# Splitting the last scan units by channel chunk, gating in place, loading half a weight block ahead, and refilling the route block of a ViT tower kernel

## The chip, the cores and the metric

One Trainium2 chip, all 8 cores, one program; each core computes 8 of 64 images and writes its own rows. The metric is the device time of one execution, that of the slowest core, in microseconds (us). A profiled execution also gives the span of each core, from its first to its last instruction.

## The reference, cut to what matters

```python
h = tok(x)                       # 16x16 patches of 64 images -> 36 tokens of 192, quantised with one scale for all images
u, z = split(h @ in_w.T)         # for each of two directions, forward and backward: 384 channels = 3 chunks of 128
u = silu(conv4(u)); dt, B, C = split(u @ xproj_w.T); dt = softplus(dt @ dt_w.T + dt_b)
hst = hst * exp(dt * A) + (dt * u) * B       # 16 states for each channel, along the 36 tokens
y = sum_n hst[n] * C[n] + u * D
y = (y * silu(z)) @ out_w.T ; h = layernorm(h + h + [fwd, bwd] @ proj_w.T + proj_b)
d = softmax(logits over tokens); c = softmax(logits over slots)          # soft mixture of 64 experts, one slot each
ys = gelu(einsum(xn, d) @ w1 + b1) @ w2 + b2 ; out = layernorm(h + einsum(ys, c))
```

## The kernel before

The program is four blocks, one after the other; at the end of each block every engine waits for every other. Each core has 288 tokens (8 images of 36). The expert weights, 32 pairs of experts, go through SBUF once on every core: a pair is a first half (`w1`) and a second half (`w2`) of 1152 KB each, 2304 columns of f32 on 128 partitions. There are 11 slots for pairs (7 `early_slots`, 1 `middle_slot`, 3 `late_slots`) and a twelfth for a first half (`w1_slot`). All weight loads are issued by SyncE (SP), in one order, through `load_w1` (its DMA is line 151) and `load_w2` (line 156).

**Patch block.** Tokens, quantisation, first layernorm.

**Mixer block** (`mixer_stage`, L476). A unit is one state of one direction for all 3 chunks, 864 columns; 32 units, u = 0 to 31, of which 0 to 15 are the forward direction. For each unit VectorE (DVE) multiplies `dtu` by the row of B (`state_in`, L951) into PSUM and scans (`scan`, L965) into one of four `flow` buffers; GpSimd (POOL) multiplies that by the row of C (`z`, L843); TensorE (PE) adds it to y in PSUM with the identity (`add_y`, L600). PE also spreads the rows of B and C over 128 partitions (L580, L588), ScalarE (ACT) keeps the row of C (`keep_c`, L771) and makes the decays (`decay`, L763). The last unit's product with C is done by DVE in three chunks (L994); then come `gate` (L975, y times silu(z), by halves of 432 columns, written over `u`) and the output products (`out_product`, L620): 12 of each direction, those of the backward direction all after the last gate, and the last three of the forward one after the last `add_y`. `row_stats` (L115) ends the block.

The three late slots lie on buffers of this block, so of their weights only one first half (pair 8, on `dt0`, `dtu0`, `gate0`) is loaded inside the block, once both forward gates are done. SP's first loads in the route block are that pair's second half, pair 9 and the first half of pair 10.

**Route block** (`route_stage`, L1028). Layernorm, logits, both softmaxes; d is turned by PE, multiplied by two masks over all four token blocks on DVE (L1109), and PE makes the expert inputs (L1168, L1170, `xs_made`). DVE and ACT then lay the first two pairs of them into `xs` (L1014, L1023), and PE turns c (L1175). SP's load of the second half of pair 10 waits for `xs_made`.

**Expert block** (`expert_stage`, L1182). DVE and ACT lay the other 30 pairs, ACT keeps the turned c (L1345) and loads the table of Gelu. PE goes through 16 groups of two pairs: `up` (L1236, 24 matmuls of first halves), `share` (L1250), `turn` (L1258), for the group before `down` (L1282, 48 matmuls of second halves) and `join` (L1290). SP loads a first half when the `up` of the pair 12 earlier is done and a second half when the `down` of the pair 11 earlier is. In the last groups `hold_clock` (L146) gives PE transposes that nobody reads. The second halves of pairs 30 and 31 come as four pieces (L1214).

Of the kernel before, what the change touches and what calls it, by code (L numbers as in the profile page):

```python
# [153 lines left out]
def load_w2(engine, mem, w, pair, loaded):  # L154
    slot = pair % SLOTS
    engine.dma_start(mem.w2_slots[slot], w["experts"][pair][:, W1_COLS:]).then_inc(loaded.w2[slot], 16)  # L156

# [314 lines left out]
PE_LAZY = {3: (2,), 5: (3, 4), 6: (5,), 12: (6, 7), 13: (8,)}  # L472
SKIP_UNITS = {8: (0, 0), 10: (0, 1), NS + 4: (1, 0), NS + 6: (1, 1)}


def mixer_stage(nc, mem, w, loaded):  # L476

    with ExitStack() as stack:
        (made, act_freed, ve_freed, lazy_made, lazy_freed, conv_started, conv_done, tap_chain, silu_done, xd_kept, high_kept, split_ready,
         split_chain, exp_done, one_made, err_done, less_error, logged, sized, dt0_ready, dt1_ready, dtu0_ready, dtu1_ready, skip_ready,  # L480
         b_made, c_made, c_kept, decayed, in_made, scanned, z_made, last_z_made, y_added, y_whole, zeroed, gate1_ready, gated, out_made,
# [4 lines left out]
                "b_made c_made c_kept decayed in_made scanned z_made last_z y_added y_whole zeroed gate1 gated out_made "  # L486
# [18 lines left out]
        def images(tile):  # L505
            return tile.rearrange("p (b t) -> p b t", t=M)

# [20 lines left out]
        with nc.Block() as block:  # L528
            @block.sync
            def _(sp):  # L530
# [9 lines left out]
                load_w1(sp, mem, w, EARLY + MIDDLE, loaded)  # L540

            @block.tensor
            def _(pe):
# [39 lines left out]
                def spread_c(u):  # L583

                    d, n = divmod(u, NS)
                    if u >= 1:
                        pe.wait_ge(c_kept, u)
                    nc.tensor.matmul(bank(mem, C_BANK, T), mem.pick[:, NS + n:NS + n + 1].broadcast_to([SPLIT, 128]), mem.split[d],  # L588
                                     start=True, stop=True).then_inc(c_made, 1)

                def add_y(u):

                    d, n = divmod(u, NS)
                    if u < UNITS - 1:
                        pe.wait_ge(z_made, u + 1)
                    for a in range(2):
                        if u == UNITS - 1:

                            pe.wait_ge(last_z_made, CH - 1 + a)
                        last = nc.tensor.matmul(bank(mem, Y_BANK[d] + a, HALF), mem.ident, half(mem.flow[u % FLOWS], a), start=n == 0, stop=n == NS - 1)  # L600
# [4 lines left out]

                def add_skip(d, a):

                    pe.wait_ge(skip_ready, d * CH + CH - 1 + a)
                    nc.tensor.matmul(bank(mem, Y_BANK[d] + a, HALF), mem.ident, half(mem.gated[d], a), start=False, stop=False)
# [7 lines left out]
                def out_product(d, c, i):  # L617

                    pe.wait_ge(gated, 2 * d + (1 if c == 0 else 2))
# [22 lines left out]
                for u in range(UNITS):  # L642
                    if u + 1 < UNITS:
                        spread_b(u + 1)
                        spread_c(u + 1)
# [917 lines left out]
```

## Time and profile before

| | us |
|---|---|
| median of 3 runs (lowest, highest) | 373.76 (372.80, 375.52) |
| the profiled execution's own time | 372.91 |
| span of its slowest core (core 2) | 371.1 |
| spans of the 8 cores | 365.7 to 371.1 |
| PE, DVE, ACT, POOL busy on core 2 | 302.3, 205.0, 119.2, 88.6 |
| DMA moved, mean rate over the span | 86.89 MB, 234 GB/s |

The profile is one execution, read on the slowest core. Times in its rows are from the span's start. "x24" is a count of instructions, and what stands in brackets is the engine's idle time before them and what ended it. An f32 matmul is two instructions on PE.

### The profile page before, as it was taken

The page shows a single profiled execution, that of the slowest core. Times are in us where ns is not written, and L with a number is a line of the kernel's source. Part 1 is how long each engine was busy: PE and PEld are TensorE (multiplying, and loading weights), DVE is VectorE, ACT ScalarE, POOL GpSimd, SP SyncE. Part 2 cuts the span into 40 slices and gives each one's busy share as a digit, 9 for nine tenths or more (in the row PEclk, how much of TensorE's full clock was granted, in tenths as well). Part 3 has the DMA queues.
Part 4 walks back from the last instruction along what each step waited for, and adds up shares of the span by engine and source line. Part 5 has one row for each costly group of instructions (what it writes and reads, how often), then busy time and mean ns, then how long its engine had stood idle before and what let it go on. Part 6 is the DMA issues. An engine that isn't in the chain of part 4 may idle for free. (4 is left out here: it accounts for less than half of the span.)

```text
span 371.1 us, 6059 instructions; the slowest of 8 cores (365.7 to 371.1 us)
## 1 busy us (share of the span) xinstructions
PE 302.3 (81%) x2433; PEld 173.6 (47%) x2433; DVE 205.0 (55%) x321; ACT 119.2 (32%) x258; POOL 88.6 (24%) x71
## 2 busy tenths in 40 slices
PE   1899997956975868787789899999989849779993
PEld 1764475632432523343367444444544414747562
DVE  5999965899998879999958221112211211110113
ACT  1101153799885656775303210000010000000012
POOL 1000022016699995666602000000000000000000
PEclk9999998955999989999999899999999987998998
DMA  7999601999995080300007999999999999999970
GB/s 185 294 328 230 129 2 45 306 319 340 349 340 213 0 256 2 127 0 0 2 0 224 301 364 317 343 335 341 347 343 348 339 345 333 333 325 343 344 250 24
DMA packets 12180, 86.89 MB, mean 234 GB/s; under 512 B 1596, under 2 KB 2348, under 8 KB 3640
## 3 DMA queue, kind: packets, MB, share of 16 engines
q1 hardware_dynamic: 11996, 86.39, 71.4%
q8 instruction: 19, 0.31, 0.4%
q14 instruction: 9, 0.07, 0.1%
q10 hardware_dynamic: 156, 0.11, 0.1%
HBM read 86.27 MB, written 0.22 MB: 233 GB/s over the span
## 5 line engine op out<-in xcount | busy, mean ns | idle before, releaser
L600 PE MATMUL psum<-flow,ident 128*128 128x432 f32 x128 | 57.8, 577 | 16.1 <-POOL flow L843 15.6
L843 POOL TENSOR_TENSOR flow<-flow,c_row 128x864 f32<-128x864 f32 x31 | 62.4, 2017 | 31.8 <-DVE flow L965 31.3
L965 DVE TENSOR_TENSOR_SCAN flow<-decay,psum 128x864 f32<-128x864 f32 x32 | 62.5, 1953 | 1.1
L1387 DVE TENSOR_TENSOR share<-psum,owner 128x288 f32<-128x288 f32 x16 | 7.3, 457 | 77.6 <-PE psum L1290 77.6
L1341 ACT ACTIVATE ys<-psum 128x192 f32<-128x192 f32 x16 | 5.3, 330 | 139.6 <-PE psum L1282 139.6
L763 ACT ACTIVATE decay<-dt,a_neg 128x280 f32<-128x280 f32 x96 | 43.5, 518 | 16.7 <-DVE flow L965 12.0
L600 PEld LDWEIGHTS psum<-flow,ident 128*128 128x128 f32 x128 | 23.4, 201 | 37.2 <-POOL flow L843 22.1
L951 DVE TENSOR_TENSOR psum<-dtu,psum 128x864 f32<-128x864 f32 x32 | 34.0, 1062 | 6.9 <-PE psum L580 4.3
L1236 PE MATMUL psum<-early_slots,xs 128*16 128x384 f32 x252 | 32.7, 506 | 0.6 <-PEq L1042 0.6
L1369 DVE COPY rows<-psum 128x384 f32<-128x384 f32 x16 | 8.9, 558 | 40.5 <-PE psum L1236 40.5
L1282 PE MATMUL psum<-early_slots,rows 128*32 128x192 f32 x504 | 27.5, 345 | 3.9 <-DMA early_slots<-in_experts 3.9
L1290 PE MATMUL psum<-ys,share 128*72 128x192 f32 x128 | 24.6, 336 | 7.1 <-ACT ys L1341 7.1
L1290 PEld LDWEIGHTS psum<-ys,share 128*72 128x72 f32 x128 | 17.2, 144 | 15.6 <-ACT ys L1341 13.7
L1282 PEld LDWEIGHTS psum<-early_slots,rows 128*32 128x32 f32 x504 | 18.7, 114 | 9.3 <-issue 5.9
L146 PE MATMUL psum<-ident 128*128 128x128 f32 x176 | 21.6, 274 | 1.0 <-PEq L528 1.0
L146 PEld LDWEIGHTS psum<-ident 128*128 128x128 f32 x176 | 19.4, 140 | 2.7 <-issue 2.4
L411 PE MATMUL psum<-early_slots,tok_wT 128*128 128x504 bf16 (+1 forms) x90 | 18.4, 339 | 1.3 <-DVE early_slots L304 1.3
L549 PE MATMUL psum<-hT,pack 96*128 96x288 f32 x48 | 16.1, 498 | 2.2 <-ACT flow L726 1.3
L580 PE MATMUL psum<-split,pick 96*128 96x288 bf16 x32 | 9.8, 307 | 9.9 <-DVE psum L951 9.9
L1236 PEld LDWEIGHTS psum<-early_slots,xs 128*16 128x16 f32 x252 | 9.1, 99 | 18.3 <-issue 18.3
L1282 PE MATMUL psum<-late_slots,rows 128*32 128x192 f32 x192 | 12.7, 378 | 5.4 <-DMA late_slots<-in_experts 5.4
L771 ACT ACTIVATE c_row<-psum 128x288 f32<-128x288 f32 x32 | 12.9, 404 | 11.9 <-PE psum L588 11.7
(218 smaller groups left out, 397.1 us busy)
## 6 DMA issues: line engine op xcount, KB each, us to landing
early_slots<-in_experts SPq DMA_DIRECT2D x42, 1152.0 KB, 30.0
late_slots<-in_experts SPq DMA_DIRECT2D x12, 1152.0 KB, 22.1
middle_slot<-in_experts SPq DMA_DIRECT2D x6, 1152.0 KB, 29.6
early_slots<-in_x_rest SPq DMA_DIRECT2D x3, 1512.0 KB, 19.7
w_slot<-in_experts SPq DMA_DIRECT2D x2, 1152.0 KB, 36.1
late_slots<-in_experts SPq DMA_DIRECT2D x2, 768.0 KB, 34.9
early_slots<-in_x_rest SPq DMA_DIRECT2D x2, 756.0 KB, 19.7
pack<-in_pack SPq DMA_DIRECT2D x1, 1201.5 KB
```

What stands on the lines that cost most here:

```text
L146: nc.tensor.transpose(bank(mem, k, 128), mem.ident, mem.ident)
L411: nc.tensor.matmul(wide, mem.tok_wT[:, kc, 0:WIDE], x[:, kc, :], start=kind == 0 and kc == 0, stop=kind == 2 and kc == KC - 1)
L549: last = nc.tensor.matmul(out, mem.in_wT[:, at:at + 128], mem.hT[:, part, :], start=part == 0, stop=part == 1)
L600: last = nc.tensor.matmul(bank(mem, Y_BANK[d] + a, HALF), mem.ident, half(mem.flow[u % FLOWS], a), start=n == 0, stop=n == NS - 1)
L763: last = nc.scalar.activation(images(chunk(mem.decay[u % DECAYS], c))[:, :, live], images(chunk(mem.dt[d], c))[:, :, live], ACT.Exp, scale ...
L771: nc.scalar.activation(mem.c_row[u % C_ROWS], bank(mem, C_BANK, T), ACT.Copy).then_inc(c_kept, 1)
L843: nc.gpsimd.tensor_tensor(chunks(mem.flow[u % FLOWS]), chunks(mem.flow[u % FLOWS]), mem.c_row[u % C_ROWS].unsqueeze(1).broadcast_to([128, ...
L951: nc.vector.tensor_tensor(chunks(in_psum()), chunks(mem.dtu[d]), row, ALU.mult).then_inc(in_made, 1)
L965: nc.vector.tensor_tensor_scan(tile[:, order], mem.decay[u % DECAYS][:, order], in_psum()[:, order], 0.0, ALU.mult, ALU.add).then_inc(scan ...
L1236: last = nc.tensor.matmul(bank(mem, UP_BANK + g % 2, HALF_HID)[row:row + 2 * IMAGES], mem.xs[:, pair, k, :], mem.w1_slots[pair % W1_SLOTS] ...
L1282: last = nc.tensor.matmul(bank(mem, DOWN_BANK, D)[32 * e:32 * (e + 1)], mem.hidden[:, c * 32:(c + 1) * 32], mem.w2_slots[(2 * g + e // 2) ...
L1290: last = nc.tensor.matmul(sums(mem, i), mem.share[:, i * BLK:(i + 1) * BLK], mem.ys, start=False, stop=g == FOURS - 1, skip_group_check=True)
```

## The change

Five edits:

1. **Last units.** Units 29, 30 and 31 are no longer states 13, 14 and 15 of all chunks but chunks 0, 1 and 2 of those three states. Their rows of B are spread together into 864 columns of PSUM (`spread_last_b`), their rows of C go into one buffer `last_c`, which is `flow3`; from unit 24 the ring of `flow` buffers has three. Each chunk of y is then whole, gated and multiplied on its own (`add_chunk`, `gate_chunk`). All forward output products are done inside the loop over units.
2. **In place.** The gate is written over `gate` and the skip term over `u`, `u0` and `u1` trade places in SBUF with `gate0`.
3. **Half ahead.** The first half of pair 8's second weights (`load_w2_part`, 1152 of 2304 columns) is loaded inside the mixer block, after y of unit 22 is added; the route block loads the rest.
4. **Route block.** The turned d goes to two PSUM banks; DVE masks token blocks 0 and 1, ACT blocks 2 and 3, and PE starts when the first two are done. DVE's subtraction of the slots' peak moves behind `d_ready`, its sums over slots behind the masks.
5. **Moved into the route block.** All pairs are laid there, the turned c is kept, the table of Gelu is loaded, PE runs `up(0)` behind three more holds, and SP loads the first half of pair 12 when the first pair's products are done.

```diff
+FIRST_PART = W2_COLS // 2
+HOLD_LAID = 3
...
+WHOLE_UNITS = 2 * NS - CH
+ROWS = [*range(27), 29, 27, 30, 28, 31]
+SHORT_RING = 24
+OUTPUT_UNITS = tuple(range(NS + 2, 2 * NS - 2)) + (NS + 4, NS + 7, NS + 10, NS + 12)
...
                 sp.wait_ge(gated, 2)
                 load_w1(sp, mem, w, EARLY + MIDDLE, loaded)
+
+                sp.wait_ge(y_added, NS + 6)
+                load_w2_part(sp, mem, w, EARLY + MIDDLE, slice(0, FIRST_PART), loaded)
...
+                def spread_last_b():
+
+                    pe.wait_ge(in_made, WHOLE_UNITS)
+                    pe.wait_ge(row_kept, len(ROWS))
...
+                def add_chunk(u):
+
+                    c = u - WHOLE_UNITS
+                    if u < UNITS - 1:
+                        pe.wait_ge(z_made, u + 1)
+                    else:
+
+                        pe.wait_ge(gated, 2 + c)
+                    for k in range(CH):
+                        if u == UNITS - 1:
+                            if k == 0:
+                                pe.wait_ge(third_z_made, 1)
+                            else:
+                                pe.wait_ge(last_z_made, k)
+                        for a in range(2):
+                            low, high = max(c * T, a * HALF), min((c + 1) * T, (a + 1) * HALF)
+                            if low < high:
+                                at = k * T - c * T
+                                last = nc.tensor.matmul(bank(mem, Y_BANK[1] + a, high - low, 128, low - a * HALF), mem.ident,
+                                                        flow(u)[:, at + low:at + high], start=False, stop=c == a + 1 and k == CH - 1, skip_group_check=True)
+                    last.then_inc(y_whole, 1)
...
-                for i in range(NBLK):
+                for i in range(2):
                     out_product(1, 0, i)
-                for i in range(NBLK):
-                    for c in range(1, CH):
+                add_chunk(UNITS - 2)
+                for i in range(2, NBLK):
+                    out_product(1, 0, i)
+                add_chunk(UNITS - 1)
+                for c in range(1, CH):
+                    for i in range(NBLK):
                         step = out_product(1, c, i)
...
                 for u in range(UNITS):
-                    keep_c(u)
+                    if u < WHOLE_UNITS:
+                        keep_c(u)
+                    if WHOLE_UNITS - 3 <= u < WHOLE_UNITS:
+                        keep_c(u + 3)
                     if u + 2 < UNITS:
                         decay(u + 2)
...
+                pool.wait_ge(scanned, UNITS)
+                tile = chunk(flow(UNITS - 1), 0)
+                nc.gpsimd.tensor_tensor(tile, tile, chunk(mem.last_c, 0), ALU.mult).then_inc(third_z_made, 1)
...
                     state_in(u)
+                    if u == UNITS - 1:
+                        gate_chunk(0)
                     scan(u)
...
+                gate_chunk(1)
                 ve.wait_ge(scanned, UNITS)
...
+                gate_chunk(2)
                 row_stats(nc, mem, ve, out_psum, out_made, 1)
...
+def freed_first_weights(nc, mem, sp, w, pair, loaded, begun):
+
+    sp.wait_ge(begun.up_made, pair - W1_SLOTS + 1)
+    load_w1(sp, mem, w, pair, loaded)
...
-                load_w2(sp, mem, w, EARLY + MIDDLE, loaded)
+                load_w2_part(sp, mem, w, EARLY + MIDDLE, slice(FIRST_PART, W2_COLS), loaded)
...
                 sp.wait_ge(xs_made, 1)
                 load_w2(sp, mem, w, SLOTS - 1, loaded)
+                freed_first_weights(nc, mem, sp, w, W1_SLOTS, loaded, begun)
...
+                ve.wait_ge(d_turned, 1)
+                ve.wait_ge(mask_made, 8)
+                for i in range(2):
+                    step = nc.vector.tensor_scalar(mem.d_pair[:, 0:2, :, i, :], d_split[0], mem.mask[:, i:i + 1], None, ALU.mult)
+                step.then_inc(d_masked, 1)
...
+                act.wait_ge(d_turned, 1)
+                act.wait_ge(mask_made, 8)
+                for i in range(2):
+                    step = nc.scalar.activation(mem.d_pair[:, 2:4, :, i, :], d_split[1], ACT.Copy, scale=mem.mask[:, i:i + 1])
+                step.then_inc(late_masked, 1)
...
+                lay_narrow(nc, mem, slice(2, PAIRS)).then_inc(begun.narrow_laid, 1)
+                act.wait_ge(c_turned, 1)
+                nc.scalar.activation(mem.cT, c_psum, ACT.Copy).then_inc(begun.c_kept, 1)
+                act.preload_act_table(ACT.Gelu)
...
+                hold_clock(nc, mem, 4, HOLD_LAID)
+                pe.wait_ge(begun.wide_laid, 1)
+                pe.wait_ge(begun.narrow_laid, 1)
+                up_products(nc, mem, pe, 0, loaded, begun)
```

## Rows read from the trace of the kernel before

**Rows 1.** Stages of core 2: engines' busy time, granted clock, DMA share, GB/s.

```profile
150.00:170.00 20.00, 16.11 (x55) 7.54 (x55) 19.13 (x14) 14.28 (x29) 12.78 (x7) 1.00 0.17 59
...
197.40:212.40 15.00, 13.75 (x110) 8.67 (x110) 7.94 (x24) 5.55 (x11) 0.90 (x1) 0.89 0.99 300
212.40:288.00 75.60, 71.13 (x846) 35.85 (x844) 15.53 (x60) 5.71 (x19) 0.00 (x0) 1.00 1.00 343
288.00:359.50 71.50, 59.11 (x646) 36.80 (x642) 8.90 (x36) 2.91 (x10) 0.00 (x0) 0.93 0.99 336
```

**Rows 2.** Timeline of SP's queue: issue start, its length, line, tile.

```profile
195.16 0.33 SPq L156 DMA_DIRECT2D late_slots<-in_experts  x1
...
208.01 0.33 SPq L156 DMA_DIRECT2D late_slots<-in_experts  x1
212.40 4.92 SPq L151 DMA_DIRECT2D early_slots<-in_experts  x4
```

**Rows 3.** The four last pieces, line 1214: issue starts, time to landing.

```profile
L1214 SPq DMA_DIRECT2D late_slots<-in_experts x4: 2440/3177/3468, 321.4 to 330.5; - x4
...
DMA to landing us min/median/max: 30.6/33.4/35.7
```

**Rows 4.** Timeline of PE on core 2, expert block.

```profile
305.54 4.07 PE L1282 MATMUL psum<-late_slots,rows 128*32 128x192 f32 x48 [5.44 <-DMA late_slots<-in_experts]
...
319.47 2.16 PE L1282 MATMUL psum<-early_slots,rows 128*32 128x192 f32 x48 [1.52 <-DMA early_slots<-in_experts]
...
334.24 3.84 PE L1282 MATMUL psum<-early_slots,rows 128*32 128x192 f32 x48 [2.36 <-DMA early_slots<-in_experts]
...
361.45 2.16 PE L1282 MATMUL psum<-late_slots,rows 128*32 128x192 f32 x48
```

**Rows 5.** Span and granted clock of two cores.

```profile
core 2: 371.1 us, clock 0.946
...
core 6: 369.8 us, clock 0.947
```

**Rows 6.** Timeline of PE on core 0, last group.

```profile
355.55 1.51 PE L1282 MATMUL psum<-late_slots,rows 128*32 128x192 f32 x32 [0.38 <-DMA late_slots<-in_experts]
```

**Rows 7.** Timeline of core 2, end of the mixer block.

```profile
183.67 2.02 POOL L843 TENSOR_TENSOR flow<-flow,c_row 128x864 f32<-128x864 f32 x1 [1.14 <-DVE flow L965]
...
184.79 1.95 DVE L965 TENSOR_TENSOR_SCAN flow<-decay,psum 128x864 f32<-128x864 f32 x1
...
186.78 1.20 DVE L994 TENSOR_TENSOR flow<-flow,c_row 128x288 f32<-128x288 f32 x3
...
188.49 0.19 PEld L600 LDWEIGHTS psum<-flow,ident 128*128 128x128 f32 x1 [0.17 <-issue]
188.69 1.33 DVE L975 TENSOR_TENSOR u<-psum,gate 128x432 f32<-128x432 f32 x2 [0.72 <-PE psum L600]
188.85 0.14 PEld L620 LDWEIGHTS psum<-mix_wT,u 128*72 128x72 f32 x1 [0.17 <-issue]
189.21 5.04 PE L620 MATMUL psum<-mix_wT,u 128*72 128x192 f32 x30
...
194.29 0.63 DVE L115 BATCH_NORM_STATS2 stats<-psum 72x6 f32<-72x192 f32 x2 [0.67 <-PE psum L620]
```

**Rows 8.** Timeline of PE's weight loads, route block.

```profile
205.16 0.30 PEld L1168 LDWEIGHTS psum<-rows,late_slots 72*128 72x128 f32 x2 [0.58 <-DVE rows L1109]
205.58 0.20 PEld L1170 LDWEIGHTS psum<-rows,late_slots 72*64 72x64 f32 x4
```

**Rows 9.** Timeline of ACT, the last row of C.

```profile
182.19 0.41 ACT L771 ACTIVATE c_row<-psum 128x288 f32<-128x288 f32 x1 [2.74 <-PE psum L588]
```

**Rows 10.** Timeline of core 2 in the route block and behind it.

```profile
204.24 0.87 DVE L1109 TENSOR_SCALAR rows<-psum,mask 72x256 f32<-72x256 f32 x2
...
208.01 0.37 ACT L1023 ACTIVATE xs<-psum 64x16 f32<-64x16 f32 x2 [5.03 <-PE psum L1170]
...
208.93 4.08 PE L1236 MATMUL psum<-early_slots,xs 128*16 128x384 f32 x24 [0.59 <-PEq L1042]
```

More of the change, by code:

```diff
@@ L641, in _ @@
                 spread_c(0)
-                for u in range(UNITS):
-                    if u + 1 < UNITS:
+                outputs = 0
+                for u in range(UNITS - 1):
+                    if u + 1 < WHOLE_UNITS:
                         spread_b(u + 1)
+                    if WHOLE_UNITS - 3 <= u < WHOLE_UNITS:
+                        spread_c(u + 3)
+                    if u + 1 < WHOLE_UNITS:
                         spread_c(u + 1)
+                    if u == WHOLE_UNITS - 1:
+                        spread_last_b()
                     for k in PE_LAZY.get(u, ()):
@@ L654, in _ @@
                         pe.wait_ge(lazy_freed, len(LAZY))
-                    if u > 0:
+                    if u > WHOLE_UNITS:
+                        add_chunk(u - 1)
+                    elif u > 0:
                         add_y(u - 1)
@@ L658, in _ @@
                         add_skip(*SKIP_UNITS[u])
-                    if NS + 1 < u < UNITS - 1:
-                        first_output(u - NS - 2)
-                add_y(UNITS - 1)
-                for k in range(NS - 3, (1 + CH) * NBLK):
-                    first_output(k)
-                for i in range(NBLK):
-                    out_product(1, 0, i)
-                for i in range(NBLK):
-                    for c in range(1, CH):
+                    for _ in range(OUTPUT_UNITS.count(u)):
+                        first_output(outputs)
+                        outputs += 1
+                assert outputs == (1 + CH) * NBLK
+                for i in range(2):
+                    out_product(1, 0, i)
+                add_chunk(UNITS - 2)
[4 more added lines that the diff above has]
+                    for i in range(NBLK):
                         step = out_product(1, c, i)
-                    if i % 2 == 1:
-                        step.then_inc(out_made, 1)
+                        if c == CH - 1 and i % 2 == 1:
+                            step.then_inc(out_made, 1)
             @block.scalar
@@ L1104, in _ @@
                 chain.settle(ve, nc.vector.reciprocal(mem.slot_stat, mem.slot_stat))
[L1106 to L1110 removed]
                 nc.vector.tensor_tensor(mem.c_soft, lc_psum, over_slots, ALU.mult).then_inc(c_ready, 1)
                 ve.wait_ge(xs_made, 1)
[L1114 removed]
+                lay_wide(nc, mem, slice(0, 2)).then_inc(begun.wide_laid, 1)
+                lay_wide(nc, mem, slice(2, PAIRS)).then_inc(begun.wide_laid, 1)
             @block.scalar
@@ L1194, in first_weights @@
                 def first_weights(pair):
-                    sp.wait_ge(up_made, pair - W1_SLOTS + 1)
-                    load_w1(sp, mem, w, pair, loaded)
+                    freed_first_weights(nc, mem, sp, w, pair, loaded, begun)
                 ahead = W1_SLOTS - SLOTS + 4
-                for pair in range(W1_SLOTS, SLOTS + ahead):
+                for pair in range(W1_SLOTS + 1, SLOTS + ahead):
                     first_weights(pair)
@@ L1259, in turn, with w2_loads @@
                     last.then_inc(turned, 1)
+                def w2_loads(pair):
+                    return pair // SLOTS + (2 if pair % SLOTS == EARLY + MIDDLE else 1)
                 def down(g):
@@ L1433, in build @@
         mixer = stack.enter_context(ExitStack())
-        allocate(nc, mixer, buffers, {"dt0": [128, W], "dtu0": [128, W], "gate0": [128, W]})
-        assert 3 * W >= W1_COLS
+        allocate(nc, mixer, buffers, {"dt0": [128, W], "dtu0": [128, W], "u0": [128, W], "u1": [128, W]})
+        assert 3 * W >= W1_COLS and 4 * W >= W1_COLS + FIRST_PART
         allocate(nc, mixer, buffers, {
@@ L1458, in build @@
             buffers[x] = [buffers[f"{x}{i}"] for i in range(n)]
-        buffers["gated"] = buffers["u"]
+        buffers["last_c"] = buffers["flow3"]
+        buffers["gated"] = buffers["gate"]
         mixer.close()
```

209 lines of the change are left out of this document (123 added, 86 removed).

## The prediction

> **What bounds the kernel now.** I read the table of stages first, with SP's queue beside it, then TensorE's timeline in the expert block, then the end of the mixer block. From 150 us to the end of the mixer block the DMA engines have almost nothing to do [rows 1]: the late slots lie on buffers in use. SP issues again at 195.16, at the start of the route block [rows 2], first bytes move at about 197.4, and from there to 359.5 the DMA share is 0.99 to 1.00 in every stage, at 300, 343 and 336 GB/s [rows 1]. That is 4.5 + 25.9 + 24.0 = 54.4 MB, and 46 half pairs of 1152 KB (1.18 MB) are 54.3 MB: exactly what is left of 64 after 18 early ones. So the tail of the kernel is one unbroken stream of 162 us, and its start and its bytes set the end.
>
> TensorE is not far from it. It waits for weights before `down`: 5.44, 1.52 and 2.36 us on core 2 [rows 4], and from 334.24 on it never waits again there. But the stream is close behind: the last piece is issued at 330.5 and lands 30.6 later, at 361.1 [rows 3], for a `down` that starts at 361.45 [rows 4]. On core 0 even the last `down` waits for it [rows 6]. A stream that starts X earlier moves every one of these waits by X, and the work behind them with it.
>
> Core 2 is also slow by luck: its `down` of 334.24 runs 3.84 us where the same 48 matmuls take 2.16 [rows 4], at the lower of the two clock levels after the wait of 2.36. Without that 1.7 us core 6 would be the slowest, at 369.8 instead of 371.1 [rows 5]. I do not count on this.
>
> **The change part by part.**
>
> *Half of a second half ahead.* 1152 columns on 128 partitions are 0.59 MB. They leave the stream and move at about 163 us, where the DMA share is near nothing [rows 1], so they cost nothing there; behind this DMA SP holds nothing until the route block. The stream gets shorter by 0.59/0.343 = 1.72 us, at the route stage's 300 GB/s by 1.97. I take **1.75**. Is a half transfer dearer by its bytes? The last four pieces (0.79, 0.79, 0.39, 0.39 MB) land from 321.4 + 35.7 = 357.1 to 361.1 [rows 3]: 1.57 MB in three transfers in 4.0 us, 393 GB/s. Small pieces in a full queue pay no bubble here. The Trainium skill, "DMA: Bandwidth & Descriptors", sections "Anatomy of one DMA" and "Bandwidth", speaks against halving: a fixed 2.0 us for each DMA plus bytes at 436 GB/s, and batches of at least 1 MiB. By that fit, measured on another issuing path, the half would save only 1.35 us and the sum below would be 2.55, an estimate. The row shows the fixed part hidden by queueing, so I stay with 1.75.
>
> *End of the mixer block.* Before: the last scan ends at 184.79 + 1.95 = 186.74, three products with C (0.40 each), the add to y, gates (0.67 each), then 15 output products of 5.04/15 = 0.336 until 194.25, and statistics [rows 7]. In the same clock, after:
> - POOL needs 2.02 + 1.14 = 3.16 a unit [rows 7], so the product of unit 29 is ready 3.16 before that of unit 30 (183.67 + 2.02 = 185.69), at 182.5. `add_chunk(29)` is six instructions of 288 columns; 432 columns step at 188.85 - 188.49 = 0.36 [rows 7], so 0.24 each, 1.45 in all: done at 184.0.
> - `gate_chunk(0)`, about 0.42 by the products with C and the gates, is queued on VectorE ahead of the last scan, which then ends at 187.15. That is a cost of 0.42.
> - TensorE: two output products to 185.95, then `add_chunk(30)`. Chunk 1 lies over two banks, so this is 12 instructions of 144 columns. The nearest rows: 0.12 each by columns [rows 7], or 0.21, the step of 128-column matmuls with their weight loads [rows 8]. It ends at 187.4 or 188.45.
> - `gate_chunk(1)` and two products with C on VectorE (0.4 each) follow it, so those products, and `add_chunk(31)` behind them, wait for it; the first third on POOL (2.02/3 = 0.67 from 187.15) is done at 187.9 and hidden. Two output products, 0.67, fit in between. `add_chunk(31)`, 1.45, ends at 189.6 or 190.65. Only eight products remain (2.69): the end is at 192.3 or 193.35, against 194.25.
>
> So this block gets shorter by 0.9 to 1.95. The rows of units 29 to 31 are the new wait: each goes PE, ACT (0.41, [rows 9]), PE within units 26 to 28, and `spread_last_b` stands behind the last of them, ahead of `add_y` on TensorE and of `state_in(29)`. Counting the hand-offs through (two keeps in a unit beside three decays, all under 3.16 us), the last B rows arrive within 0.1 us of when VectorE asks. Bounds: 0, or one more spread and keep, 0.8. The ring of three is covered: a scan waits for the add of three units earlier, some 3.5 us done by then. The early output products fit in TensorE's idle time (busy 16.11 of 20 [rows 1]). I take **1.2** for the block, nearer to the pitch of rows 8, since those instructions are nearest in width. The next stage, and SP's first load with it, starts that much sooner.
>
> *Route block.* Masks: 0.87 us on VectorE for all four blocks [rows 10] become about 0.6 on two engines at once, and d is ready a little sooner; `xs_made` some 0.65 earlier within the block. ACT's exponent of the slots now waits behind its masks, but c is wanted only after `xs_made`. Laying costs the same work, `up(0)` runs before the barrier and right behind holds instead of after an idle 0.59 us at a lower clock (4.08 us [rows 10]); pair 12's first half is issued some 3 us earlier relative to the block's start than 212.40 - 195.16 [rows 2]. None of it is in the sum: TensorE gets 1 to 2 us more on top of 1.2, and it would only wait longer for weights, as it does three times by 1.5 us and more [rows 4]. What it must do is keep the queue filled. With 0.59 MB less, the four loads at the block's start last 4.13/0.300 = 13.8 us instead of 15.7; the next load is issued 12.85 us after the first [rows 2], 0.65 less now, and needs some 2.2 us to its first byte (195.16 to 197.4, the same lag as the others have). 12.2 against 13.8: fed without a gap, at 343 GB/s even (12.0) with 0.2 of one. If the route block got no faster, the gap would be up to 0.8.
>
> *In place.* The same instructions on other buffers: nothing, since each write follows its readers through waits that are there already.
>
> *Sum.* 1.2 + 1.75 = 2.95, call it 3.0. The profiled execution's own 372.91 becomes 369.9; the median of the runs is 0.85 above that execution, so the forecast is 373.76 - 2.95 = **370.8**.
>
> **The rivals.**
>
> *Only the bytes count.* The narrow pieces, `gate_chunk(0)` before the last scan and a wait for the last rows (0.9 - 0.8) eat the block's gain: 1.75 less at most a small gap, 372.1 (371.9 to 373.0). For it: three new hand-offs on the last units; against it: seven of 15 products leave the end.
>
> *More than counted.* Narrow pieces at 0.12 (1.95), bytes at 300 GB/s (1.97) and no core with a slow `down` at the end (1.3, rows 5): up to 5.2, about 369.0 (368.6 to 370.0). For it: one core of eight sets the time now.
>
> *Slower, by TensorE's clock.* If the waits for gate and products between `add_chunk(30)` and `add_chunk(31)` bring TensorE to its 1.2 GHz level, everything behind runs twice as long: 1.45 + 2.69 = 4.1 more, less 1.2 and 1.75, so 1.2 us slower than before, about 375.0. Rows 4 and 10 show falls after waits of 2.36 and, at the barrier, 0.59 us. By my count these waits are 0.4 us at most, in a stretch that otherwise issues all the time. It decides if the level falls before `add_chunk(31)`.
>
> **How the numbers follow.** Forecast 0.55, only the bytes 0.18, more than counted 0.20, slower 0.07. The range 368.6 to 373.0 holds the first three but for their edges; outside lie the slower case and some drift between runs. About 1% (3.7 us) is what a measurement of this kernel can tell from no change. Faster than 370.0: all of the third case and about a fifth of the first, 0.32. Slower than 377.5 is only the far end of the fourth, 0.03. The rest, 0.65, is within 1%.
>
> **What would show it.** In the new profile: a transfer of 576 KB landing near 166 us; SP's first route load 1 to 2 us earlier than 195.16; DMA share 0.99 or more from two us later to the end, with no gap before pair 12; last landing about 3 us before 361.1; TensorE's waits before `down` still there. A step between units 28 and 29 longer than 3.3 us would show the rows too late; a granted clock of half in the last 6 us of the mixer block the slower case. I would be wrong altogether if the stream's rate changed: 1% of it is 1.6 us, half of the gain.

## The result and the profile after

The changed kernel takes 370.51 us (median of 7 runs, 369.18 to 371.36), the kernel before in the same measurement 373.95 us (7 runs, 372.8 to 375.52): a ratio of 0.9891, 95% interval 0.9864 to 0.9918. A second measurement gave 369.63 against 372.84, 0.9928 [0.9904, 0.9952]. The forecast was 370.8, and its sum 2.95 us; the medians differ by 3.4 and 3.2 us. The profiled execution took 370.6 us (forecast for the one of before: 372.91 to 369.9). Executions in which the cores of one die show a lower granted clock and take over 1% longer are left out of every ratio and mean here. The size is right. The terms of the sum are not: two were too small (one of them stood at nothing), one was missing, and one is there only in part.

The slowest core is now core 7, and its rows stand here. First the table of stages (stretch in us; its length; busy time with instruction counts of PE, PEld, DVE, ACT, POOL; granted clock, DMA share, GB/s), against [rows 1]:

```profile
150.00:170.00 20.00, 16.83 (x60) 8.51 (x61) 19.55 (x14) 13.40 (x28) 12.75 (x7) 1.00 0.28 88
192.52:194.80 2.28, 2.22 (x21) 2.25 (x22) 1.75 (x10) 0.30 (x2) 1.69 (x8) 1.00 0.09 12
194.80:209.20 14.40, 14.16 (x113) 9.13 (x113) 7.63 (x23) 6.10 (x13) 0.86 (x1) 0.88 0.97 324
209.20:288.00 78.80, 73.88 (x874) 36.60 (x870) 16.10 (x61) 5.63 (x19) 0.00 (x0) 1.00 1.00 331
288.00:357.00 69.00, 56.64 (x623) 36.30 (x620) 8.33 (x35) 3.51 (x12) 0.00 (x0) 0.93 0.99 334
```

The half is moved where it should be: 150 to 170 us carries 88 GB/s instead of 59, and 29 GB/s times 20 us is 0.58 MB. The stream starts 2.64 us earlier (192.52 against 195.16 [rows 2]). But its first stretch has a share of 0.97, not 0.99, and this execution's rate is 331 and 334 GB/s behind it, where before had 343 and 336.

SP's queue (issue start, its length; the first row is two loads, the half ahead at 162.08 and the route block's first at 192.52) and the four last pieces, against [rows 2, 3]:

```profile
162.08 30.77 SPq L163 DMA_DIRECT2D late_slots<-in_experts  x2
...
204.98 0.33 SPq L158 DMA_DIRECT2D late_slots<-in_experts  x1
209.21 5.33 SPq L153 DMA_DIRECT2D early_slots<-in_experts  x4
```

```profile
L1364 SPq DMA_DIRECT2D late_slots<-in_experts x4: 588/3288/3678, 317.9 to 328.3; - x4
...
DMA to landing us min/median/max: 32.1/35.7/37.1
```

Counted from the route block's first load, the load behind `xs_made` is issued at 12.46 us (204.98 - 192.52) instead of 12.85, and pair 12's first half at 16.69 instead of 17.24. That is 0.39 and 0.55 us, where I had said 0.65 and 3.

The end of the mixer block, against [rows 7] (all engines, weight loads left out):

```profile
179.84 2.01 POOL L930 TENSOR_TENSOR flow<-flow 128x864 f32<-128x864 f32 x1 [1.06 <-DVE flow L1058]
...
181.91 1.72 PE L667 MATMUL psum<-flow,ident 128*128 128x288 f32 x6 [1.03 <-POOL flow L930]
...
183.85 0.45 DVE L1079 TENSOR_TENSOR gate<-psum,gate 128x288 f32<-128x288 f32 x1
184.22 1.94 DVE L1058 TENSOR_TENSOR_SCAN flow<-decay,psum 128x864 f32<-128x864 f32 x1
...
185.06 1.67 PE L667 MATMUL psum<-flow,ident 128*128 128x144 f32 x12
186.24 0.79 POOL L978 TENSOR_TENSOR flow<-flow 128x288 f32<-128x288 f32 x1 [1.30 <-DVE flow L1058]
...
186.77 0.46 DVE L1079 TENSOR_TENSOR gate<-psum,gate 128x288 f32<-128x288 f32 x1 [0.60 <-PE psum L667]
187.14 0.82 DVE L1101 TENSOR_TENSOR flow<-flow 128x288 f32<-128x288 f32 x2
...
187.28 1.72 PE L667 MATMUL psum<-flow,ident 128*128 128x288 f32 x6
...
188.84 2.76 PE L685 MATMUL psum<-mix_wT,gate 128*72 128x192 f32 x16
...
190.99 1.27 DVE L117 BATCH_NORM_STATS2 stats<-psum 72x6 f32<-72x192 f32 x4 [1.49 <-PE psum L685]
192.52 0.33 SPq L163 DMA_DIRECT2D late_slots<-in_experts  x1
```

The steps come in the order forecast. `gate_chunk(0)` moves the last scan's start by 0.37 (183.85 to 184.22); the 12 narrow instructions take 1.67 us, between the 1.45 and 2.5 of the two bounds; eight output products (x16, two instructions each) remain, 2.76 us.

TensorE's waits before `down`, against [rows 4]:

```profile
302.67 4.07 PE L1426 MATMUL psum<-late_slots,rows 128*32 128x192 f32 x48 [5.62 <-DMA late_slots<-in_experts]
...
317.20 3.83 PE L1426 MATMUL psum<-early_slots,rows 128*32 128x192 f32 x48 [2.40 <-DMA early_slots<-in_experts]
...
332.38 2.16 PE L1426 MATMUL psum<-early_slots,rows 128*32 128x192 f32 x48 [1.09 <-DMA early_slots<-in_experts]
...
358.64 1.51 PE L1426 MATMUL psum<-late_slots,rows 128*32 128x192 f32 x32 [0.66 <-DMA late_slots<-in_experts]
360.50 0.86 PE L1426 MATMUL psum<-late_slots,rows 128*32 128x192 f32 x16 [0.35 <-DMA late_slots<-in_experts]
```

The slowest core still waits for weights, now to its very last product: the stream bounds it, as read before.

One core of one execution is a noisy witness, since the cores' streams differ by up to 3 us in length. So the rest of this text uses two figures over all eight cores. From traces: the mean of the cores' times between marks. From the timed runs: the mean of the eight cores' spans, as the **difference to the kernel before in the same measurement**, with a standard error. There were three such measurements, the last of them on another chip; the mean span of the kernel before was 368.9, 369.0 and 368.2 us in them. The time of a kernel is that of its slowest core, so a ratio can move a little less than this mean: the changed kernel has -4.0 us on the mean and -3.2 on the median time, both from the second measurement.

Traces, means of eight cores (us; unit u's start is its `state_in`; R is the start of the masks in the route block, which comes with SP's first load there):

| | units 17 to 29 | unit 29 to R | R | R to last landing |
|---|---|---|---|---|
| before | 38.45 | 17.79 | 193.73 | 165.82 |
| changed | 37.75 | 15.82 | 190.72 | 166.25 |

So the whole gain of that execution lies ahead of R, 3.0 us (0.7 in units 17 to 29, 2.0 behind them, 0.3 ahead of them), and the stream behind it is no shorter though it has 0.59 MB less to move. (In the second trace of the changed kernel, taken later, it is 165.5, 0.3 shorter than before.) That was the puzzle: **units 17 to 29 got shorter, which I hadn't counted, and the stream didn't, which I had.**

### The profile page after: what moved, and what is told of

Read it like the earlier page. It is cut to its first block and busy times, and to the rows that moved or that the text cites. A ratio compares the mean times of both kernels' runs of the same rounds, so it can differ in the third digit from the quotient of the medians.

```text
span 368.8 us, 6097 instructions; the slowest of 8 cores (362.0 to 368.8 us)
## 1 busy us (share of the span) xinstructions
PE 300.8 (82%) x2449; PEld 174.9 (47%) x2449; DVE 204.1 (55%) x321; ACT 119.3 (32%) x260; POOL 90.3 (24%) x72
## 5 line engine op out<-in xcount | busy, mean ns | idle before, releaser
L926 POOL TENSOR_TENSOR flow<-flow,c_row 128x864 f32<-128x864 f32 x29 | 58.5, 2026 | 27.7 <-DVE flow L1058 26.1
L642 PE MATMUL psum<-flow,ident 128*128 128x432 f32 x116 | 51.5, 568 | 11.9 <-POOL flow L926 11.3
L642 PEld LDWEIGHTS psum<-flow,ident 128*128 128x128 f32 x116 | 20.7, 196 | 29.5 <-POOL flow L926 16.4
L148 PE MATMUL psum<-ident 128*128 128x128 f32 x179 | 22.4, 276 | 1.0 <-PEq L558 1.0
L308 DVE TENSOR_TENSOR early_slots<-early_slots 128x1512 f32<-128x1512 f32 (+2 forms) x12 | 15.7, 1350 | 1.4 <-DMA early_slots<-in_x_rest 1.4
L613 PE MATMUL psum<-split,pick 96*128 96x288 bf16 x29 | 8.8, 305 | 9.3 <-DVE psum L1044 8.9
```

The source lines that it names most:

```text
L148: nc.tensor.transpose(bank(mem, k, 128), mem.ident, mem.ident)
L308: nc.vector.tensor_tensor(rest(p, half), raw, high(p, half), ALU.subtract).then_inc(rest_made, 1)
L926: nc.gpsimd.tensor_tensor(chunks(flow(u)), chunks(flow(u)), mem.c_row[u % C_ROWS].unsqueeze(1).broadcast_to([128, CH, T]), ALU.mult).then_ ...
```

## The experiments

My theory at this point: three causes ahead of R (the wait order in `state_in`, the last states by channel chunk, little else), and behind it the half ahead, which loses part of its bytes in a gap, because the queue runs dry at the route block's start. Rivals: the loop is shorter for another reason; the half ahead, or the route block, does all or nothing.

**1. The order of two waits.** In `state_in` the change also swaps two lines: `scanned` is now waited for ahead of `b_made`. Taken back in the changed kernel, and made alone in the kernel before:

```
 def state_in(u):                      # old_wait_order; new_wait_order the other way round
+    ve.wait_ge(b_made, min(u, WHOLE_UNITS) + 1)
     if u >= 1:
         ve.wait_ge(scanned, u)
-    ve.wait_ge(b_made, min(u, WHOLE_UNITS) + 1)
```

> The changed kernel with one thing undone that the forecast did not cost: in state_in VectorE waits for the rows of B first and for its own scan last, as before. Theory (the order of the two waits is worth 0.07 us a unit): the step from scan to scan goes back from 3.085 to 3.155 us, the stretch from unit 17 to unit 29 from 37.75 to 38.45, the route block starts about 0.85 later counted from unit 17 and some 1.3 later counted from unit 0; the kernel takes about 1.3 us more than the changed one, ratio to the kernel before about 0.993. Rival (the shorter step comes from the gate and skip written in place, or from the output products placed elsewhere): the step stays 3.085 and the time that of the changed kernel, 0.989.

> The kernel before with only the two waits of state_in exchanged: scan first, rows of B last. Theory: the step is 3.085 us, unit 17 to unit 29 takes 37.7, from unit 17 the route block starts 1.0 earlier (14 steps), and 0 to 1.2 more in the forward half, where later waits of units 12 to 17 may eat it; the stream of weights moves with it: 1.0 to 2.0 us less, ratio 0.995 to 0.997. Rival (step tied to other edits): step 3.155, ratio 1.000.

Measured: old_wait_order 0.9906 [0.988, 0.9931], mean span -3.2 +- 0.2; new_wait_order 0.9972 [0.9953, 0.999], -0.9 +- 0.2. VectorE's timeline of old_wait_order (core 0) and then of new_wait_order (core 2), with TensorE's row that makes the next row of B:

```profile
162.17 1.95 DVE L1058 TENSOR_TENSOR_SCAN flow<-decay,psum 128x864 f32<-128x864 f32 x1
...
162.28 0.28 PE L613 MATMUL psum<-split,pick 96*128 96x288 bf16 x1
...
164.23 1.06 DVE L1044 TENSOR_TENSOR psum<-dtu,psum 128x864 f32<-128x864 f32 x1
...
165.33 1.95 DVE L1058 TENSOR_TENSOR_SCAN flow<-decay,psum 128x864 f32<-128x864 f32 x1
```

```profile
161.28 1.95 DVE L965 TENSOR_TENSOR_SCAN flow<-decay,psum 128x864 f32<-128x864 f32 x1
...
161.39 0.28 PE L580 MATMUL psum<-split,pick 96*128 96x288 bf16 x1
...
163.27 1.06 DVE L951 TENSOR_TENSOR psum<-dtu,psum 128x864 f32<-128x864 f32 x1
...
164.36 1.95 DVE L965 TENSOR_TENSOR_SCAN flow<-decay,psum 128x864 f32<-128x864 f32 x1
```

From the scan's end to the next `state_in` it is 0.11 us (164.12 to 164.23) with `b_made` first and 0.04 (163.23 to 163.27) with `b_made` last: 0.07 a unit, on the engine whose chain sets the loop. Ten of the twelve steps of units 17 to 29 have it; ahead of units 19 and 20 a gate stands between scan and `state_in`, and the order makes no difference there. Units 17 to 29 take 38.45 and 37.75 in these two kernels, the same as before and changed.

Which of the two semaphores comes last? The row of B is made at 161.39 + 0.28 = 161.67, 1.56 us before the scan ends; in old_wait_order the distance is the same. So `scanned` comes last in both kernels, and **the quicker order waits first for the semaphore that comes last, and then for the one that came long before**. Why that is quicker no run here shows.

The swap alone is worth 0.9 us of span; the theory holds, the rival (nothing) falls. Both sizes were put a little too high: 1.0 to 2.0 expected and 0.9 measured, and in the changed kernel 1.3 expected and 0.8 +- 0.3 measured (-4.0 to -3.2). In that direction the ratio alone couldn't tell (0.9906 lies in the changed kernel's two intervals); the trace does.

**2. The last states by whole units again**, with the old end of the mixer block:

```
-                for u in range(UNITS - 1):
-                    if u + 1 < WHOLE_UNITS:
+                for u in range(UNITS):
+                    if u + 1 < UNITS:
...
-                    if u > WHOLE_UNITS:
-                        add_chunk(u - 1)
```

> The changed kernel with the last units whole again: states 13, 14, 15 of all chunks, gates by halves, output products behind the last gate; in place, half ahead, wait order and route block as in the changed kernel. Theory: from the start of unit 29 to the route block 17.65 us instead of 15.82 (17.79 before, less two steps of 0.07), everything else unchanged, so 1.8 us more than the changed kernel, ratio 0.994. Rival (the forecast's own middle value): 1.2 more, 0.992.

Measured: 0.9903 [0.9877, 0.9929], mean span -2.6 +- 0.3, so 1.4 us less gain than the changed kernel's -4.0. In its trace unit 29 to R takes 17.66 instead of 15.82: the chunked end is worth 1.84 us there. The 1.4 has an error of 0.4, so the span doesn't tell the theory's 1.8 from the rival's 1.2, and the ratio lies in the changed kernel's two intervals; for the block the trace decides. The difference between 1.84 and 1.4 comes back in experiment 5.

**3. The half ahead, taken back into the route block:**

```
-                sp.wait_ge(y_added, NS + 6)
-                load_w2_part(sp, mem, w, EARLY + MIDDLE, slice(0, FIRST_PART), loaded)
...
-                load_w2_part(sp, mem, w, EARLY + MIDDLE, slice(FIRST_PART, W2_COLS), loaded)
+                load_w2(sp, mem, w, EARLY + MIDDLE, loaded)
```

> The changed kernel with the second half of pair 8 loaded whole in the route block again. Theory (the stream sets the end, bytes count at about 340 GB/s, but 4.13 MB at the start of the route block run out before the next load's first byte on some cores): the mixer block as in the changed kernel, the DMA share in the route block back from 0.94 to 1.00, so 1.75 us more less some 0.7 of gap that goes away: about 1.0 us more than the changed kernel, ratio 0.992. Rival one (bytes count in full, the gap costs nothing): 1.75 more, 0.994. Rival two (stream from route start to last landing took 166.3 us on the mean of cores in the changed profile against 165.8 before, so the half saves nothing): 0, ratio 0.989.

> The changed kernel without the half of a w2 ahead once more, beside the three others on this chip. Both theories: 365.6 us on the mean of the cores as before, ratio 0.991, with the queue dry for 0.3 us.

Measured: 0.991 [0.9892, 0.9929] with -3.4 +- 0.2, and 0.9908 [0.9886, 0.9929] with -3.6 +- 0.2. The half is worth 0.4 to 0.6 us (+- 0.3), not 1.75. That is less than the theory's 1.0, too, and rival two (nothing) isn't ruled out by it.

**4. The gap, from both sides.** The changed kernel again; with the old route and expert blocks; with 0.34 MB of pair 10 asked for ahead of the wait for `xs_made`; and with all of pair 8 ahead as well:

```
 load_w1(sp, mem, w, SLOTS - 1, loaded)                                      # fill
+load_w2_part(sp, mem, w, SLOTS - 1, slice(HELD_COLS, W2_COLS), loaded)      # HELD_COLS = NBLK * D + 3 * T
 sp.wait_ge(xs_made, 1)
-load_w2(sp, mem, w, SLOTS - 1, loaded)
+load_w2_part(sp, mem, w, SLOTS - 1, slice(0, HELD_COLS), loaded)
...
-    hold_clock(nc, mem, 4, HOLD_LAID)                                       # old_route: both blocks as before
-    pe.wait_ge(begun.wide_laid, 1)
-    pe.wait_ge(begun.narrow_laid, 1)
-    up_products(nc, mem, pe, 0, loaded, begun)
...
+sp.wait_ge(y_whole, 3)                                                      # whole_ahead, in the mixer block
+load_w2_part(sp, mem, w, EARLY + MIDDLE, slice(FIRST_PART, W2_COLS), loaded)
```

The lines of old_route stand for the whole of edits 4 and 5, which it takes back. whole_ahead also lays `gate0` and `xd1` elsewhere, so that the place is free in time. What its second wait is for is the first whole chunk of the backward y, not the forward sum that the expectation names; on core 0 that load is issued at 182.2 and landed by 186.1, ahead of R at 191.1.

> The changed kernel itself once more, so that the three beside it are compared on one chip. Both theories: ratio 0.989 of the kernel before, within 0.987 to 0.992. In its trace both expect SyncE's queue to run dry after the masks' start again, about 0.9 us on the mean of the cores in the first 25 us, against 0.3 us in the kernel before.

> The changed kernel with the route block and the expert block as they were: masks by expert parity on VectorE, later lays and the first up products in the expert block; the mixer block, its wait order and the half of a w2 ahead stay. Theory (the span is set by when the route block starts and by the queue's bytes and gaps): only the loads that wait for the gathered tokens and for the first up products come later, 0.4 us for the one and 0.5 us for the other, on a queue that is already dry there, so the gap grows by up to 0.5 us, ratio 0.989 to 0.991. Rival (the route block's own shortening carries the gain, 2 to 2.8 us of TensorE's first products): 0.994 to 0.996.

> The changed kernel with one load split: of pair 10's down weights the last 672 columns, which lie where nothing of the route block is read, are asked for ahead of the wait for the gathered tokens, and the rest behind it, so that the queue has 0.34 MB more to move while it waits. Theory (0.6 us of what the half load saves is given back as a gap on the queue): the gap falls from 0.9 to about 0.3 us, ratio 0.9875. Rival (the gap is hidden, or the stream's own rate sets the end whatever is ahead): ratio 0.989, no change against the changed kernel in the same call.

> The filled kernel with the other half of pair 8's down weights asked for inside the mixer block too, when the first direction's last sum is made (gate0 and xd1 lie elsewhere, so that the place is free by then): the route block then starts its stream with pair 9. Theory (every byte moved ahead of the masks counts at the stream's rate): 0.59 MB at 335 GB/s is 1.75 us, and the gap of 0.6 us is filled, so 2.3 us under the changed kernel, ratio 0.983; less what the shorter queue runs dry again, by then up to 1.7 us, which gives 0.987. Rival (the stream takes about 166 us whatever was loaded ahead): 0.989, no change against the changed kernel.

> The kernel with the old route and expert blocks and without the half of a w2 ahead: of the change, only the mixer block's last states, the gates in place and the wait order are left. As the runs so far stand, taking back the route block cost 1.5 us of the mean of the eight cores' spans (366.5 against 365.0), and its trace has SyncE's queue dry for 1.86 us instead of 0.73. Theory now (the route block is worth nothing by itself; it only lets the dry queue go on earlier): with the half back behind the masks the queue doesn't run dry (0.3 us), and the old route block costs nothing, 365.6 us on the mean of the cores as without the half alone, ratio 0.991. Rival (the route block's earlier first products carry the gain by themselves): another 1.5 us, 367.1 us, ratio 0.995.

> The old route and expert blocks with the half of a w2 ahead, as before in this study (366.5 us on the mean of the cores, queue dry for 1.86 us), and with the last 672 columns of pair 10's down weights asked for ahead of the wait for the gathered tokens. Theory (the dry queue is the old route block's whole price): 0.34 MB at 335 GB/s fills 1.0 us of the gap, 365.5 us on the mean of the cores, ratio 0.992. Rival (the price is TensorE's later start): no change, 366.5 us, ratio 0.995.

> The changed kernel with both halves of pair 8's down weights asked for inside the mixer block, without the split of pair 10's. The one with the split took 364.0 us on the mean of the cores against 365.0 of the changed kernel, with a gap of 1.21 us. Theory (bytes ahead less gap): without the split the gap is 1.0 us longer, 2.2 us, so that nearly all of the second half's 1.75 us is lost again: 364.9 us on the mean of the cores, ratio 0.992. Rival (the split is worth nothing, as it was in the changed kernel, 365.1 against 365.0): 364.0 us, ratio 0.990.

Measured, sorted by what is ahead. "Gap" is the DMA engines' idle time from R + 2.2 to R + 25 (1 less the DMA share in five windows, cut at 8, 12, 16 and 20 us, a share above 1 counted as no gap; means of eight cores), "pair 12" the issue of its first half after R, "`up(0)`" the time from the first to the last of its products.

| kernel | ratio, interval | mean span | gap | pair 12 | `up(0)` |
|---|---|---|---|---|---|
| before | 1 | 0 | 0.3 | 17.4 | 4.4 |
| old_route_no_half | 0.9941 [0.9919, 0.9963] | -2.4 +- 0.4 | 0.4 | 17.9 | 4.7 |
| no_half (two) | 0.9910, 0.9908 | -3.4, -3.6 +- 0.2 | 0.2 to 0.3 | 16.3 | 3.6 |
| old_route | 0.9953 [0.9925, 0.9981] | -2.4 +- 0.2 | 1.9 | 18.2 | 5.2 |
| old_route_fill | 0.9928 [0.99, 0.9956] | -2.9 +- 0.3 | 1.4 | 18.3 | 5.1 |
| changed (two traces) | 0.9891, 0.9928 | -4.0 +- 0.3 | 0.9, 0.7 | 16.3, 16.5 | 3.6, 3.7 |
| fill | 0.9918 [0.9886, 0.9949] | -3.9 +- 0.3 | 0.5 | 16.1 | 3.4 |
| whole_ahead | 0.9892 [0.9868, 0.9915] | -4.1 +- 0.3 | 2.6 | 16.5 | 3.6 |
| whole_ahead_fill | 0.9904 [0.9874, 0.9934] | -5.0 +- 0.3 | 1.2 | 15.9 | 3.2 |

The gap can be seen in two windows of 4 us on one core (core 0, 12 to 20 us after R; columns as in the table of stages): changed_again, old_route, no_half_again, whole_ahead.

```profile
203.52:207.52 4.00, 4.00 (x28) 1.81 (x31) 0.88 (x4) 2.77 (x6) 0.00 (x0) 0.57 0.91 256
207.52:211.52 4.00, 3.52 (x39) 1.16 (x31) 1.47 (x6) 0.36 (x1) 0.00 (x0) 1.00 0.85 276
```

```profile
202.61:206.61 4.00, 3.55 (x26) 1.66 (x26) 0.98 (x4) 2.51 (x6) 0.00 (x0) 0.57 0.82 198
206.61:210.61 4.00, 4.00 (x29) 0.79 (x19) 0.56 (x1) 0.26 (x1) 0.00 (x0) 0.58 0.84 256
```

```profile
201.78:205.78 4.00, 4.00 (x28) 1.82 (x31) 0.89 (x4) 2.77 (x6) 0.00 (x0) 0.57 0.97 293
205.78:209.78 4.00, 3.52 (x35) 1.17 (x31) 1.47 (x6) 0.36 (x1) 0.00 (x0) 1.00 1.01 309
```

```profile
203.10:207.10 4.00, 4.00 (x28) 1.86 (x31) 0.88 (x4) 2.78 (x6) 0.00 (x0) 0.58 0.68 205
207.10:211.10 4.00, 3.52 (x35) 1.17 (x31) 1.47 (x6) 0.36 (x1) 0.00 (x0) 1.00 0.87 283
```

What follows:
- **Bytes that go ahead leave the queue dry where its next load has to wait.** With nothing of pair 8 ahead there is next to no gap, with half of it 0.7 to 0.9 us, with all of it 2.6 us. The second half shows it best: 0.59 MB at 335 GB/s is 1.75 us, the gap grew by 1.7 to 1.9, and the span didn't move (-4.1 against -4.0, +- 0.4). Filling that gap by 1.4 us brought 0.9 +- 0.4 (whole_ahead to whole_ahead_fill), by 0.5 us in the old route block 0.5 +- 0.4 (1.0 of each was expected, and neither theory nor rival is ruled out). In the changed kernel the fill's 0.3 us of gap is below what I can measure (0.1 +- 0.4 the wrong way), and whole_ahead_fill, 1.0 +- 0.4 under the changed kernel, is at the low end of its theory (2.3 less up to 1.7); its ratio alone fits the rival.
- **The gap isn't the whole account, since TensorE is close behind.** Where the stream sets the end, the last piece's products begin 0.14 us after it has landed. In whole_ahead they begin 1.0 to 1.9 us after it on five of eight cores, 0.9 on the mean; in the changed kernel's two traces the mean is 0.3 and 0.4. The last products of its cores 2 and 0, the first without a wait for weights, the second with one:

```profile
356.77 2.16 PE L1429 MATMUL psum<-late_slots,rows 128*32 128x192 f32 x48
```

```profile
355.61 0.86 PE L1429 MATMUL psum<-late_slots,rows 128*32 128x192 f32 x16 [0.35 <-DMA late_slots<-in_experts]
```

From R to the last landing it is 164.5 us there, against 166.3 and 165.5 in the changed kernel. So part of what the second half saved may have been lost at TensorE's end and not in the gap. One execution of each doesn't part the two.
- **The route block counts, though not as I said.** Taken back it costs 1.6 +- 0.4 us (ratio 0.9953, the rival's number): the gap grows by 1.0 to 1.1, since pair 12's load waits for `up(0)`, 18.2 us after R instead of 16.4. My expectation of 0.5 more was too small, since `up(0)` itself takes 5.2 us there and not the 4.08 of [rows 10]: on core 0 all of it lies at the lower level (0.57 and 0.58 in both windows; 0.50 from 203.2 to 209.9). TensorE comes late to the last piece there, too, 0.7 us after it on the mean instead of 0.3 and 0.4. Together that is about the 1.6.
- That isn't all of it. Without the half there is next to no gap with either route block, and old_route_no_half still gains less than no_half by 1.0 to 1.2 us (+- 0.45). My theory (nothing) misses there, the rival (1.5) is nearer. `up(0)` ends 1.9 us later (18.8 against 16.9 after R), so TensorE comes later to the end of its steps, but the mean time from last landing to the end is 8.8 against 8.5 and 8.7 only. **This remainder is open**; so is why the half's 1.75 less 0.5 of gap measured 0.5 +- 0.3.

**5. Across the traces: who keeps the clock.** No kernel was made for this one. TensorE's granted clock in the route block, where `up(0)` runs, differs between kernels with the same instructions there. Windows of 2 us on core 0, changed_again and then old_wait_order:

```profile
201.52:203.52 2.00, 2.00 (x20) 1.44 (x20) 0.78 (x3) 0.00 (x0) 0.00 (x0) 1.00 0.95 275
203.52:205.52 2.00, 2.00 (x14) 1.22 (x15) 0.88 (x4) 1.55 (x6) 0.00 (x0) 0.57 1.08 290
205.52:207.52 2.00, 2.00 (x16) 0.59 (x16) 0.00 (x0) 1.22 (x1) 0.00 (x0) 0.58 0.75 221
```

```profile
202.77:204.77 2.00, 2.00 (x20) 1.44 (x20) 0.78 (x3) 0.00 (x0) 0.00 (x0) 1.00 0.95 285
204.77:206.77 2.00, 2.00 (x24) 1.13 (x27) 0.88 (x4) 1.55 (x6) 0.00 (x0) 1.00 0.97 396
206.77:208.77 2.00, 1.72 (x20) 0.38 (x12) 0.00 (x0) 1.22 (x1) 0.00 (x0) 1.00 1.01 336
```

and `up(0)` in the two, in TensorE's timeline:

```profile
205.00 3.83 PE L1147 MATMUL psum<-early_slots,xs 128*16 128x384 f32 x24
```

```profile
205.71 2.78 PE L1147 MATMUL psum<-early_slots,xs 128*16 128x384 f32 x24
```

In the changed kernel's two traces 13 of 16 cores fall to the 1.2 GHz level here (0.50 from 203.9 to 207.2 on core 0 of changed_again) and have an `up(0)` of 3.5 to 4.2 us; in old_wait_order and whole_units all 16 stay at 2.4 GHz, with 2.78 or 2.79 on every core, and pair 12's load comes 15.1 us after R instead of 16.4. Over all seven traces with both edits and the new route block, 15 of 56 cores keep the level. The gap is 0.4 in both instead of 0.7 to 0.9. So the two edits that shorten the mixer block together lose 0.3 to 0.5 us of gap behind it. Taken off the 1.84 of the trace this leaves about the 1.4 of experiment 2; with that one's error of 0.4 it is a fit and no proof. What in the shorter mixer block makes the clock fall 12 us after its end I did not find out. TensorE's busy time doesn't tell the cores apart: in the 14 us from 1.5 before R it is 12.78 us on core 0 of changed_again, which falls, and 12.79 on its core 6 and on core 0 of old_wait_order, which don't.

## Why the prediction was right, and where it wasn't

The time was right because the parts add up to it, not because each was, and that is in part luck: the half brought about a third of what the sum gave it, and an edit that I hadn't seen and a route block that I had put at nothing made up for it. By the runs (mean spans): the wait order 0.9, the chunked end 1.4, half and route block together 1.6 (-2.4 for old_route_no_half to -4.0); 3.9 in sum, 4.0 measured. The forecast had 0, 1.2 and 1.75.

- *What bounds the kernel:* held. The stream is dense behind the gap in every kernel (0.99 to 1.00), an earlier R moves the end, and the slowest core of the changed kernel waits for its last piece. But TensorE is as close as the prediction feared: on three cores of that trace it comes to the last piece 0.2 to 1.0 us after it has landed.
- *End of the mixer block, 1.2:* mis-sized. It is 1.84 in the trace, near the upper bound of 1.95 (so that "more than counted" was right in this term). The narrow instructions step at 1.67/12 = 0.14 us; I took a value nearer to 0.21 of [rows 8], "since those instructions are nearest in width". The duration lay much nearer to the count by columns.
- *The signs named:* SP's first load came 2.64 us earlier, more than the 1 to 2 named, and the queue was not dense from two us later on; the half's transfer landed at 165.9 on core 7, as said.
- *The last rows of B and C:* 0 of the bounds 0 to 0.8, as taken. `state_in(29)` follows its scan on the loop's step.
- *Wait order:* missed altogether. I read the two lines as the same waits. Neither sum nor rivals hold it.
- *Half ahead, 1.75, and route block, nothing in the sum:* the split between them was wrong. The half gives 0.4 to 0.6 with the new route block, and nothing with the old one (-2.4 with it and -2.4 without, +- 0.5). I tested the queue against the load behind `xs_made` alone ("with 0.2 of one"); the next load, pair 12's, comes late as well: it was to be "some 3 us earlier", and it is 0.9 to 1.1 (17.4 to 16.3 and 16.5, means of eight cores), because `up(0)` still meets the lower clock on most cores. The prediction took the idle 0.59 us at the barrier for what brings `up(0)` to the lower level in [rows 10] and counted on its going away; but in that trace the level falls at 208.24, before that wait begins at 208.34 (rows at the end of this item). The 4.08 us of [rows 10] should have been kept as a bound. The warning that an unimproved route block makes a gap of up to 0.8 named the right mechanism; it makes 1.0 to 1.1 more than the new one. Two windows of core 2 of the kernel before, columns as in the table of stages:

```profile
207.50:208.24 0.74, 0.74 (x10) 0.47 (x9) 0.23 (x2) 0.21 (x2) 0.00 (x0) 1.00 1.07 274
208.24:208.34 0.10, 0.10 (x2) 0.00 (x0) 0.03 (x1) 0.10 (x1) 0.00 (x0) 0.51 0.27 92
```

- *A half's price by its bytes:* the Trainium skill, "DMA: Bandwidth & Descriptors", section "Anatomy of one DMA", gives a fixed 2.0 us for each DMA plus the bytes at 436 GB/s, measured on another issuing path; since the other half stays a DMA, this half would save 1.35 us by it, an estimate. No run here tells 1.35 from 1.75, since the gap takes more than their difference; that a second half made the gap grow by 1.7 to 1.9 us fits 1.75 better.
- *In place:* nothing, as said, so far as known: no run takes it back alone, and old_route_no_half's -2.4, which holds it, is no more than 0.9 and 1.4. *Slower by TensorE's clock:* not in the last states, where the prediction put it (1.00 up to R on all 16 cores of the two traces), but in the route block behind.

whole_ahead_fill has the best mean span (-5.0 against -4.0, +- 0.4); by the ratios, 0.9904 beside 0.9928 in one measurement, it isn't told apart from the changed kernel.

## What to carry to other kernels

Before bytes are moved out of a stream, follow its queue load by load to the point where every later load is free to go: each load that waits for a result is a place where the shorter queue can run dry, and bytes taken out ahead of it can come back as idle time. An edit that looks hidden, because the engine it helps waits anyway, may be what feeds the queue. And read a diff for the order of waits, too: here the engine that sets the loop went on sooner with the wait that ends last put first. Two kernels that differ in nothing else settle it.

## What the hardware showed that I hadn't expected

- The order in which two waits stand ahead of an instruction is worth 0.07 us each time on VectorE: 0.11 us from the scan's end to the next `state_in` with the wait for the scan, which comes last, directly ahead of the instruction, and 0.04 with it first and the wait for a semaphore that came 1.56 us before behind it. Over units 17 to 29 that is 0.70 us on the mean of the cores, in ten steps.
- The clock of a stretch can depend on what was shortened 12 us earlier, by a way that stays open: the same `up(0)` takes 2.78 or 2.79 us on 16 of 16 cores with either of two edits taken back and 3.5 to 4.2 on 13 of 16 with both in.
- The stream's rate was 343 GB/s on core 2 of the one execution and 331 on core 7 of the other, in nearly the same stretch and with a share of 1.00 in both. A change of 1% in the bytes can't be read from one core of one trace.
